# The second unit's q and k made inside the first unit, and the third unit's gate one body later

**Profiler page.** One profiled execution on the slowest core, in us unless ns is written; L12 is line 12 of the kernel. 1 busy time (PEld: TensorE's weight loads), 2 busy tenths in 40 slices (PEclk: granted clock), 3 DMA queues, 4 the chain that ended last, 5 costly groups with the idle time before them and its releaser, 6 DMA issues.

```text
span 731.1 us, 12964 instructions
## 1 busy us (share of the span) xinstructions
PE 682.9 (93%) x4210; PEld 292.5 (40%) x4210; DVE 522.9 (72%) x1438; ACT 470.1 (64%) x994; POOL 295.6 (40%) x651
## 2 busy tenths in 40 slices
PE   6789898899999999999999999999999999999975
PEld 3335454454543422434334344343343433433433
DVE  6555676777798689777876876886877787786133
ACT  2246766676675586686686677778668666667721
POOL 7433345334171071182362445426418235045252
PEclk9968999999997999999999999999999999999997
DMA  3762542817436236433415525225243341140010
GB/s 86 181 207 67 161 110 68 257 52 221 105 112 185 60 95 188 122 94 103 145 35 164 137 63 175 78 71 162 77 137 91 105 121 34 35 127 8 2 54 16
DMA packets 81787, 78.76 MB, mean 108 GB/s; under 512 B 6580, under 2 KB 78388, under 8 KB 81720
## 3 DMA queue, kind: packets, MB, share of 16 engines
q1 hardware_dynamic: 81618, 77.90, 37.1%
q10 hardware_dynamic: 102, 0.02, 0.0%
HBM read 44.81 MB, written 32.52 MB: 106 GB/s over the span
## 4 chain that ended last, share of the span: by engine, by line
PE 76%; ACT 6%; DVE 6%; POOL 4%; issue 3%; DMA 3%; SPq 1%; POOLq 0%; DVEq 0%; ACTq 0%
PE pv_ps L998 21%; PE shared L954 18%; PE st_ps L972 17%; PE shared L1037 7%; PE shared L1048 4%; ACT probs L817 3%; PE shared L1041 3%; DVE neg_max L1205 2%; PE shared L1031 2%; PE shared L1025 1%; PE st_ps L975 1%; DMA k_scratch<-k_parts 1%; ACT att_u L828 1%; DVE masked L1202 1%; DMA qstk<-off_rows 1%
## 5 line engine op out<-in xcount | busy, mean ns | idle before, releaser
L817 ACT ACTIVATE probs<-st_ps 128x512 f32<-128x512 f32 (+3 forms) x768 | 372.8, 545 | 146.5 <-PE st_ps L972 99.7
L1205 DVE TENSOR_REDUCE neg_max<-shared 128x1 f32<-128x512 f32 x512 | 327.7, 684 | 75.9 <-PE shared L954 72.1
L972 PE MATMUL st_ps<-qstk,kstk 75*128 75x512 bf16 (+3 forms) x768 | 261.0, 359 | 14.3 <-ACT probs L817 13.0
L954 PE MATMUL shared<-kstk,qstk 72*128 72x512 bf16 (+3 forms) x752 | 243.0, 362 | 6.6 <-DVE neg_max L1202 2.3
L998 PE MATMUL pv_ps<-probs,vpad 128*32 128x512 f32 (+3 forms) x1536 | 187.3, 560 | 0.7 <-ACT probs L817 0.7
L1202 DVE CUSTOM_DVE_ANT_0 masked<-shared,mask_q 128x128 bf16<-128x128 f32 (+3 forms) x256 | 114.3, 487 | 46.7 <-PE shared L954 44.7
L954 PEld LDWEIGHTS shared<-kstk,qstk 72*128 72x128 bf16 x752 | 72.0, 99 | 168.2 <-DVE neg_max L1205 71.7
L972 PEld LDWEIGHTS st_ps<-qstk,kstk 75*128 75x128 bf16 x768 | 75.3, 99 | 89.8 <-ACT probs L817 38.5
L659 POOL CAST max_cols<-neg_max 128x16 bf16<-128x16 f32 x48 | 9.4, 197 | 147.1 <-DVE neg_max L1205 88.9
L998 PEld LDWEIGHTS pv_ps<-probs,vpad 128*32 128x32 f32 x1536 | 30.5, 109 | 65.1 <-ACT probs L817 35.2
L975 PE MATMUL st_ps<-mask_k,id_b 128*128 128x128 bf16 x256 | 56.0, 225 | 0.0
(11 more groups left out here) (164 smaller groups left out, 658.0 us busy)
## 6 DMA issues: line engine op xcount, KB each, us to landing
qstk<-q_scratch SPq DMA_DIRECT2D x48, 288.0 KB
kstk<-k_scratch SPq DMA_DIRECT2D x48, 288.0 KB
q_scratch<-q_parts SPq DMA_DIRECT2D x33, 384.0 KB, 3.9
k_scratch<-k_parts SPq DMA_DIRECT2D x33, 384.0 KB, 4.7
w_post<-in_w_exp SPq DMA_DIRECT2D x8, 579.5 KB, 4.9
rows_post<-in_rows_exp SPq DMA_DIRECT2D x8, 384.0 KB, 3.5
w_in<-in_w_exp SPq DMA_DIRECT2D x8, 193.0 KB, 3.1
q_scratch<-q_parts SPq DMA_DIRECT2D x6, 192.0 KB, 4.1
```

Of the source, the lines that this page charges most:

```text
L817: nc.scalar.activation(probs[:, tick % PBUF, slot, lo:S], st_ps[:, (NJ * tick + slot) % RING, lo:S], ACT.Exp, scale=SCALE).then_inc(exp_do ...
L954: nc.tensor.matmul(dst[:, 0:keys], qstk[0:KROWS, h, t * P:(t + 1) * P], kstk[0:KROWS, h, 0:keys], start=True, stop=True).then_inc(s_full, 1)
L972: ins = nc.tensor.matmul(st_ps[:, i % RING, lo:S], kstk[0:KALL, h, key * P:(key + 1) * P], qstk[0:KALL, h, lo:S], start=True, stop=(b.step ...
L1205: ins = v.tensor_reduce(found, scores, AX.X, ALU.max, negate=True)
```

**Old kernel.**

| what | value |
|---|---|
| median of three runs | 730.16 us |
| the profiled execution, its span | 732.86 us, 731.1 us |
| busy: TensorE, VectorE, ScalarE, GpSimd | 93%, 72%, 64%, 40% of the span |
| mean granted clock of TensorE | 0.975 of full speed |
| transpose of off1, body u = 0 | starts at 43.41 us |

**Reference program.**

```python
h = _layernorm(x) * (1 + ca) + sa                    # x: 4 batches of 512 tokens, 128 features
x = x + ga * attention_16_heads_causal(h)            # head width 8
h = _layernorm(x) * (1 + cb) + sb
# a gate picks 2 of 4 experts per batch; each is an encoder layer (full attention + feed-forward)
gate_logits = h.mean(axis=1) @ gate_w.T + gate_b
x = x + gb * sum(weight_e * encoder_layer_e(h) for e in top_2(gate_logits))
```

**Modification.** In the opening body (u = -1) the second unit's q, k, their second parts and their stores leave, and are carried out by body u = 0 at ticks 1 to 4. Stack 0 of the first unit moves from tick 4 to tick 12, the stores of the second half of its parts ("scr1") come straight after stack 1's loads; the layer norm's scaling, v, the values' placing, hT and the first row-maxima split get other places, as do the products that occupy TensorE ("warm"). The constants for the gate are made at off0 instead of vp2. The gate of the third unit leaves body u = 3 and is carried out by body u = 4, the first wide unit, at ticks 1 to 5. No arithmetic changes.

```diff
 OPENING_PLACES = {
-    "stk1": (4, 1), "stk0": (4, 2), "ln1s": (8, 3), "ln1a": (9, 1), "nm1": (9, 1), "no1": (9, 3),
-    "off0": (11, 3), "stk2": (12, 1), "hT-": (12, 2), "hT": (12, 2), "v-": (13, 0), "v": (13, 0),
-    "q": (13, 2), "vp0": (13, 3), "vp1": (14, 3), "vp2": (15, 1), "k": (14, 2), "q2": (15, 0), "scrq": (15, 1),
-    "k2": (15, 2), "scrk": (15, 3),
+    "stk1": (4, 1), "stk0": (12, 0), "ln1s": (8, 3), "ln1a": (9, 1), "nm1": (9, 1), "no1": (11, 3),
+    "mx0": (11, 2), "off0": (11, 3), "stk2": (12, 1), "v-": (11, 3), "v": (11, 3), "vp0": (12, 3), "vp1": (13, 3),
+    "vp2": (14, 3), "hT-": (15, 0), "hT": (15, 0),
 }
-OPENING_ITEMS = [(8, 0, "warm1"), (11, 3, "warm2"), (12, 2, "stk3"), (14, 0, "loadA"), (14, 0, "warm1"), (15, 1, "warm1")]
+OPENING_ITEMS = [(4, 1, "scr1"), (8, 0, "warm1"), (11, 3, "warm2"), (12, 2, "stk3"), (14, 0, "loadA"), (13, 0, "warm1"),
+                 (14, 2, "warm1")]
+OPENING_LATER = {
+    "q": (1, 1), "k": (2, 1), "q2": (2, 3), "scrq": (3, 0), "k2": (3, 2), "scrk": (4, 0),
+}
+GATE_LATER = {"gsum": (1, 3), "gate": (2, 2), "rank": (3, 2), "pick": (4, 2), "sel": (5, 0)}
...
+def pass_on(src, dst, places):
+
+    src.items = [i for i in src.items if i[2] not in places]
+    dst.items += [(*places[name], name, src) for name in places]
...
+pass_on(BODIES[1], BODIES[2], OPENING_LATER)
+pass_on(BODIES[5], BODIES[6], GATE_LATER)
...
-                    if u < 0 and name == "stk0":
-                        store_first_parts(1)
+                elif name == "scr1":
+                    store_first_parts(1)
...
-                elif u == -1 and name == "vp2":
+                elif u == -1 and name == "off0":
                     gate_constants()
```

More of the change, by code:

```diff
@@ L145, in __init__ @@
             items = [i for i in items if i[2] not in ("stk3", "loadA")]
-        self.items = sorted(items, key=lambda i: (i[0], i[1]))
+        self.items = [(t, c, name, self) for t, c, name in items]
     def score(self, tick):
@@ L151, in score @@
         return knd, v, 2 + tick // T if tick < 8 else (tick - 8) // T
+def pass_on(src, dst, places):
+    src.items = [i for i in src.items if i[2] not in places]
+    dst.items += [(*places[name], name, src) for name in places]
 BODIES = [Body(u) for u in range(-2, NU + 1)]
+pass_on(BODIES[1], BODIES[2], OPENING_LATER)
+pass_on(BODIES[5], BODIES[6], GATE_LATER)
+for body in BODIES:
+    body.items.sort(key=lambda i: (i[0], i[1]))
 def walk(slot_step, item):
@@ L163, in walk @@
                 slot_step(b, tick, slot)
-                for t, c, name in b.items:
+                for t, c, name, of in b.items:
                     if (t, c) == (tick, slot):
-                        item(b, name)
+                        item(of, name)
 class Shared:
```

**Estimate beforehand.** GpSimd was taken to bound the opening and VectorE the fourth body. Gains of 2 (opening), 3 (its clock), 2.5 (gate) and 2.5 us (its clock) sum to 10 us: 720 us, 8 times in 10 between 712 and 729.

**After the run.** Run time went up by 0.92%.

| | before | changed |
|---|---|---|
| median of 15 runs | 730.70 us (723.34 to 737.36) | 734.29 us (732.56 to 738.52) |
| ratio to before | | 1.0092 (95%: 1.0065 to 1.0120) |
| profiled execution, its span | 732.86 us, 731.1 us | 732.74 us, 731.0 us |
| busy TensorE | 682.9 us | 676.0 us |
| mean granted clock | 0.975 | 0.984 |

A forecast was written before the change was run, and what follows sets the result against it.

The forecast's parts named there:

- The transpose of off1 comes 4 us earlier, near 39.5.: Opening: GpSimd freed of q and k, VectorE's maxima unpaused, so the transpose starts 4 us earlier; net gain 2 us.
- q and k cost 1.1 us each inside ticks 1 and 2.: First unit: both products come back where TensorE is already full, 1.1 us each at full clock; net opening gain 2 us.
- The second unit's stacks may land after tick 8 wants them; then 738 us.: Parts stored at ticks 3 and 4, TensorE stalls at tick 8, clock falls again: 738 us; chance given for slower 0.07.
- An even chance that the opening keeps 2.4 GHz.: Stretch from 45 to 58 us, at half clock before: about 6 us hang on it, counted as 3 us.
- The gate's move wins 2.5 us and 2.5 us of clock.: Fourth body: VectorE's 3 us of gate operations nearly free in the wide unit, 2.5 us; clock probably, 2.5 us in the mean.

The follow-up runs named there:

- the first four experiments: Gate's move alone on the old opening (0.9959); changed kernel with q, k at tick 0 (0.9954), off2 from ScalarE's queue (1.0062), or stack 0 before stores (1.0073).

**Why the prediction was wrong.**

The forecast was 720 us, 10 us faster; measured were 734.29 us, against 730.70 before: 0.5% slower by the medians, 0.9% by the ratio (1.0092, 1.0065 to 1.0120). **The main cause is the place of the second unit's q and k, at ticks 1 and 2 of the first unit.** With those items and their stores alone moved up (to tick 0, k's stores to tick 1) the kernel took 723.64 us, ratio 0.9954 (0.9910 to 0.9999). The traces of the changed kernel and of that one part by 10 us up to the second attention copy (ScalarE's copy of a finished head-group pair): 4.2 us between the transpose of off1 (row maxima that the first unit's next exponentials need) and v's products, 4.0 us from there to the first copy, where TensorE stands 3.7 us at tick 8 (there the second unit's row maxima begin, and want its first stack of q and k), and 1.7 us more, with TensorE at 1.2 GHz behind that wait. This division is read from the two traces; no run separates the parts.

- **"The transpose of off1 comes 4 us earlier, near 39.5."** This step failed first. GpSimd was indeed free early (its split of the maxima starts at 36.56 instead of 42.30), but the transpose starts at 43.38 instead of 43.41. TensorE came to tick 0 early and waited there, 2.96 us for stack 0 and 2.90 us for stack 2, until 41.49; from there to the transpose it took 1.9 us more, at 1.2 GHz. With stack 0 loaded first again, the wait for stack 2 was 4.62 us and the time 733.74 us. The old trace had the limit in view, in the two rows of the kernel before that follow: TensorE waited for stack 2 until 40.20, and for GpSimd's split only 1.38 us. So without an earlier stack 2 about 1.4 us was all that could be won there. I removed the wait that ended last and counted on more than the whole of it, without asking what else TensorE needed.

```profile
40.20 0.28 PE L954 MATMUL shared<-kstk,qstk 72*128 72x128 bf16 x2 [0.57 <-DMA kstk<-k_scratch]
...
43.41 0.29 PE L1007 MATMUL shared<-id_b,max_cols 128*128 128x128 bf16 x1 [1.38 <-POOL max_cols L663]
```

- **"q and k cost 1.1 us each inside ticks 1 and 2."** The products measured that (1.12 us each), but they were not the whole cost. For each of them ScalarE makes two copies ahead of its exponentials, and TensorE waits 1.21 and 1.10 us for an exponential. From off1's transpose to v's products TensorE was busy for 10.3 us and idle for 2.3; with both products at tick 0 it was busy for 7.5 and idle for 0.9. So the 4.2 us above are 1.4 us of more idle time and 2.8 us of more busy time. The products are 2.2 us of that; some of the rest is the lower clock, which lasted here until about 46 us and there until about 42: the first eight value products took 1.67 us instead of 1.07.
- **"The second unit's stacks may land after tick 8 wants them; then 738 us."** I named this as the other side and gave slower by over 1% only 0.07. The late landing, the stall and the second fall of the clock happened, and they are one half of the main cause; the median stayed under 738 us. In the changed kernel k's product starts at 51.0, its stores are issued from 56.35, the stack's loads only at 63.98, and TensorE stops at 65.4. The profile blames the 12 KB load of off2 (row maxima that the next exponentials need), which stands behind them in SyncE's queue. With off2 issued from ScalarE's queue the kernel took 732.32 us and TensorE stopped for the stack itself, 2.63 us: there the chain from k's product to the stack lasted from 50.3 to 68.63, 18 us, and tick 8 began 14.5 us after the product. The Trainium skill, "DMA: Bandwidth & Descriptors", section "Issuing engines are not separate DMA queues", says that another issuing engine saves only issue time. Here the move saved the small load more than that, for it no longer stood behind SyncE's wait (issued at 59.07 instead of 65.17); it did nothing for the stack, which SyncE still issued only after its stores, at 63.27.
- **"An even chance that the opening keeps 2.4 GHz."** The clock fell twice, for 7 us from about 39 and for 7 us from about 70, each time during or right behind a wait for data. And the 17 us that I meant to win back were not the kernel's habit: with the gate's move alone, where the opening is the old one, the stretch at 1.2 GHz was 3.4 us, as in a second trace of the kernel before, and the first copy started at 63.7 and 64.3 us instead of 69.05. Much of the gain was thus there already in other executions of the kernel before. And the rest of the new opening won nothing that can be seen: with q and k at tick 0 the first copy starts at 63.61 us and the kernel took 723.64 us (721.86 to 730.94), with the old opening and the gate's move alone 63.72 us and 724.30 us (721.22 to 730.43).
- **"The gate's move wins 2.5 us and 2.5 us of clock."** The sum held where the clock had fallen, its parts did not. From the seventh to the ninth attention copy, the stretch that holds both places of the gate, the two traces of before took 55.8 us, the changed kernel 51.5 and the gate's move alone 51.4. With the gate back in its old body and the clock still up, that stretch took 52.1 us. By these traces the work itself is worth about 0.6 us, and the rest is the clock. VectorE's 3 us of small operations were mostly not on TensorE's path, which waited there for maxima 1.5 us in all. In medians, the move alone gave 724.30 us (ratio 0.9959, 0.9918 to 1.0001), but beside the new opening it was worth nothing that can be measured: with the gate put back the kernel took 735.21 us, ratio 1.0082 (1.0048 to 1.0115).

What stays open: why one and the same opening has 3 us or 17 us at the lower clock, and how often the fall near 230 us comes, since only profiled executions show it.

**What to carry to other kernels.**

Before you take a removed wait for a gain, list what else the next instruction needs and when that arrives: here the stack arrived only 3 us ahead of the transpose that was to come 4 us earlier. When work is moved later, count its chain back from the consumer: 18 us of copies, stores and loads against 14.5 us of ticks is a stall, whatever the engines' busy shares are. In this kernel work for a later unit belongs into a wait that is there anyway, as q and k into TensorE's wait for stack 2, and not into ticks whose exponentials need ScalarE, which also copies that work's results.

**What the runs showed of the hardware that was not expected.**

One and the same opening left TensorE at 1.2 GHz for 3.4 us in two traces and for 17 us in another, worth some 5 us of the kernel's time; in body u = 3 the fall near 230 us came in two traces with the gate there (old opening) and not in a third (new opening). Beside the first four experiments the kernel before took from 723.15 us, at a mean clock of 0.988, to 736.52 us, at 0.968. The Trainium skill, "TensorE: Matmul & The Clock Gate", section "Part 1: The HAM clock gate (the "warmup" mystery)", says that the window in which activity is judged runs free of the kernel, so that the same kernel shows cold stretches of different length from run to run. The traces agree with that; that it is the cause here was not tested.
